# Writing the weighted values of a deformable sampling channel by channel instead of tap by tap

## Chip, cores and metric

One Trainium2 chip, one core. The metric is the device time of one launch in microseconds (us), the median over runs of the same program.

## The reference, cut to what matters

The input is 4 images of 32x32 positions with 64 channels, in float32. The network runs a deformable attention on each image, then an attention over the 1024 positions of the image, then a mixture of two out of eight experts. The change lies in the first part. There, each position has 4 groups of 16 channels, and each group looks at 9 taps that lie at offsets computed from the data. A tap's key and value are mixed from four neighbouring positions (the corners):

```python
out = gather(y0, x0) * (1 - wy_) * (1 - wx_) + gather(y0, x0 + 1) * (1 - wy_) * wx_ \
    + gather(y0 + 1, x0) * wy_ * (1 - wx_) + gather(y0 + 1, x0 + 1) * wy_ * wx_
return out * mask[:, None]
...
attn = jax.nn.softmax(jnp.einsum('bgnc,bgckn->bgnk', qf, ks_), axis=-1)
out = jnp.einsum('bgnk,bgckn->bgnc', attn, vs_)
```

For one position and one group, then, the output's 16 channels are each a sum over 9 taps x 4 corners = 36 products of a weight and a gathered value.

## The kernel before, in words

Positions lie on the 128 partitions, so an image is 8 tiles of 128 positions, and the four images are 32 tiles. For each image the kernel works out keys, values and sampling positions with convolutions (`first_stage` on TensorE, `positions` on VectorE), writes a table of all 2x2 neighbourhoods to memory, and then samples tile by tile. While one image is sampled, other images are in other stages: the first steps of the next ones, `whole` (the mixing of the last tap of each group as matrix products, for images 1 to 3), and the dense attention and experts of the image before. VectorE, ScalarE and TensorE each run one hand-written order of these stages (`turn`), and wait for each other on semaphores.

**Fetching.** GpSimd (POOL, L329 to L341) issues one indirect DMA for each tap of a tile: 36 for each tile of the first image, 32 for the others (their last tap of each group comes another way). That is 8 x 36 + 24 x 32 = 1056 gathers. `nbr` has two slots, so that tile t+2 goes where tile t was: POOL waits for `slot_ready` (L335), which VectorE raises in `fill` (L1072) by copying the tile's row numbers into `slot`, after its last read of that slot.

**Sampling.** `attend` (L1075, VectorE) takes a tile step by step, each step waiting for the one before (`Chain.link`). L1086 copies the queries to PSUM; L1092 waits for the tile's gathers and multiplies the 144 x 16 gathered keys (4 groups x 36 corners, 16 channels) by the query, into `prod`; L1095 sums over the 16 channels, which lie side by side in `prod`; L1097 to L1108 make the softmax, with one exponential on ScalarE (L467); L1111 writes the 144 weights to `wdesk` in PSUM; L1113 multiplies the 144 x 16 gathered values by the weights, into `prod` again; L1115 sums over the 36 corners of each group and channel into `otok`; L1072 releases the slot. `prod` holds 2304 float32 values for each partition. L1113 stores it in the order group, corner, channel, so L1115 reads with a step of 16 values (64 bytes) along the corners that it sums.

**Other lines that the prediction speaks of.** In `positions`, L1035 (VectorE) multiplies two arrays and stores the products 4 values (16 bytes) apart, in `cw`; both of its inputs have a step of 2 values. L1040 and L1041 set parts of `cw` to constants: L1040 in runs of 4 values, L1041 single values 36 values (144 bytes) apart. L1042 reads one input with a step of 2 values. L1133 is a multiplication of 512 values that lie side by side. In `experts`, L1230 multiplies 512 values that lie side by side, and L1234 sums over 8 experts with a step of 64 values (256 bytes). On GpSimd, L316 and L318 set values that lie side by side, L326 single values 32 values (128 bytes) apart.

Of the kernel before, what the change touches and what calls it, by code (L numbers as in the profile page):

```python
# [15 lines left out]
ALU = mybir.AluOpType  # L16
ACT = mybir.ActivationFunctionType
AX = mybir.AxisListType

B, H, W, C = 4, 32, 32, 64  # L20
P = 128
# [3 lines left out]
G, HC, K2 = 4, 16, 9  # L25
GK = G * K2
# [75 lines left out]
def build(nc, x, consts, taps, select, out):  # L102
    ctx = ExitStack()
    with ctx:
# [53 lines left out]
        otok = m.take(P, T * C).rearrange("p (t c) -> p t c", t=T)  # L158
# [8 lines left out]
        prod = m.take(P, GK * 64)  # L167
# [74 lines left out]
        wdesk = desk[:, C:C + 4 * GK].rearrange("p (j k) -> p j k", k=4)  # L242
# [674 lines left out]
        def _(dve):  # L917
            V = nc.vector
# [151 lines left out]
            def fill(h, t):  # L1070

                V.tensor_scalar(slot[:, h, :], idx[:, bass.ds(t, 1), :], 0, None, ALU.add)\  # L1072
                    .then_inc(s["slot_ready"], 1)

            def attend(b, tile):  # L1075

                t, h, pair = b * T + tile, tile % 2, b * (T // 2) + tile // 2
                ch = Chain(dve, s["steps2"], t * S2)
                nb = nbr[:, h, :, :].rearrange("p j (k n) -> p (j k) n", k=4)
                keys = nb[:, :, 0:HC].rearrange("p (g j) c -> p g j c", g=G)  # L1080
                vals = nb[:, :, HC:2 * HC]
                cwt = cw[:, bass.ds(t, 1), :, :]
                mt = msk[:, bass.ds(t, 1), :].to_broadcast([P, G, K2])
                by_g = lambda a: a[:, :].rearrange("p (g j) -> p g j", g=G)

                ch.link(V.tensor_copy(qdesk, qtok[:, bass.ds(t, 1), :].rearrange("p o (g c) -> p (o g) c", g=G)))  # L1086
                if isinstance(b, int) and b == 0:
                    dve.wait_ge(gathered[h], pair * (16 * GK) + 16 * GK)
                else:
                    dve.wait_ge(gathered[h], pair * (16 * len(FETCHED)) + (T // 2) * 16 * NW + 16 * len(FETCHED))  # L1090
                    dve.wait_ge(entry_loaded[h], pair * 16 - (T // 2) * 16 + 16)
                ch.link(V.tensor_tensor(  # L1092
                    prod.rearrange("p (g j c) -> p g j c", g=G, c=HC), keys,
                    qdesk.unsqueeze(2).to_broadcast([P, G, 4 * K2, HC]), ALU.mult))
                ch.link(V.tensor_reduce(kd[:, :, :].rearrange("p j k -> p (j k)"),  # L1095
                                        prod.rearrange("p (j c) -> p j c", c=HC), AX.X, ALU.add))
                ch.link(V.tensor_tensor(kd[:, :, :], kd[:, :, :], cwt, ALU.mult))  # L1097
                ch.link(V.tensor_reduce(sc[:, :], kd[:, :, :], AX.X, ALU.add))
                ch.link(V.tensor_tensor(by_g(sc), by_g(sc), mt, ALU.mult))

                ch.link(V.tensor_reduce(small[:, 192:196], by_g(sc), AX.X, ALU.max))
                V.tensor_tensor(by_g(sc), by_g(sc), small[:, 192:196].unsqueeze(2).to_broadcast([P, G, K2]),  # L1102
                                ALU.subtract).then_inc(s["shifted"], 1)
                dve.wait_ge(s["exp_ready"], t + 1)
                ch.link(V.tensor_reduce(small[:, 196:200], by_g(ex), AX.X, ALU.add))
                ch.link(V.reciprocal(small[:, 196:200], small[:, 196:200]))
                ch.link(V.tensor_tensor(by_g(ex), by_g(ex), mt, ALU.mult))
                ch.link(V.tensor_tensor(by_g(ex), by_g(ex), small[:, 196:200].unsqueeze(2).to_broadcast([P, G, K2]),  # L1108
                                        ALU.mult))

                ch.link(V.tensor_tensor(wdesk, cwt, ex[:, :].unsqueeze(2).to_broadcast([P, GK, 4]), ALU.mult))  # L1111
                pv = prod.rearrange("p (j c) -> p j c", c=HC)
                ch.link(V.tensor_tensor(pv, vals, wdesk.rearrange("p j k -> p (j k)").unsqueeze(2)  # L1113
                                        .to_broadcast([P, 4 * GK, HC]), ALU.mult))
                ch.link(V.tensor_reduce(  # L1115
                    otok[:, tile, :].rearrange("p (g c) -> p g c", g=G),
                    prod.rearrange("p (g j c) -> p g c j", g=G, c=HC), AX.X, ALU.add))
                assert ch.n == S2, ("S2", ch.n)
                if isinstance(b, int) and b == 0 and tile >= T - 2:
                    V.memset(nbr[:, h, K2 - 1::K2, 2 * HC:], 0.0).then_inc(s["cleared"], 1)  # L1120
                    dve.wait_ge(s["cleared"], h + 1)
                fill(h, t + 2)
# [118 lines left out]
            def turn(b, first=None, second=None, third=None):  # L1241
# [3 lines left out]
                for t in range(T):  # L1245
                    image = first if t < 4 else second
                    if image is not None:
                        if t % 4 == 0:
                            ch = Chain(dve, s["steps1"], image * S1 + image - 1)
                        for i in (0, 1):  # L1250
                            if t % 4 < 2:
                                first_steps[2 * (t % 4) + i](image, ch)
                            else:
                                whole((image - 1) * NW + 2 * (t % 4 - 2) + i)
                    if third is not None:

                        h = t - (2 if first is None else 4)
                        if h == -1:
                            stacks(third)
                        if h == 0:  # L1260
                            maxima(third, 0)
                        if 0 <= h < NH - 1:
                            maxima(third, h + 1)
                        if h == NH - 1:
                            routed = route(third)
                    if b is not None:
                        attend(b, t)
                    if third is not None and h == NH - 1:
                        experts(third, *routed)
# [4 lines left out]
            ch = Chain(dve, s["steps1"], 0)  # L1274
# [135 lines left out]
```

## Time and profile before

| | |
|---|---|
| median of 3 runs | 1658.85 us (1656.04 to 1662.89) |
| the profiled execution | 1661.34 us, its span on the core 1659.5 us |
| VectorE (DVE) busy | 1023.1 us, 62% |
| GpSimd (POOL) busy | 1019.2 us, 61% |
| TensorE (PE) busy | 994.6 us, 60% |
| ScalarE (ACT) busy | 433.2 us, 26% |

In the profile, "busy" is time in which an instruction runs on the engine. POOL's time is almost all gathers. The span is the stretch from the program's first to its last instruction on the core; the execution's own time lies 1.8 us above it. A line of a view names an instruction's line in the kernel, its engine and operation, and its tiles as written<-read; most tiles share one large buffer and read as `arena`.

### The profile page before, as it was taken

The numbers are of one execution on the slowest core, as the hardware profiler recorded it, in microseconds if no ns is written. First come the engines' busy times: TensorE is split into PE (matmuls) and PEld (weight loads), VectorE is DVE, ScalarE is ACT, GpSimd is POOL, SyncE is SP. The second block draws the span as 40 slices with busy tenths as digits, with TensorE's granted clock in tenths as the row PEclk, the third lists the DMA queues.
The fourth block names the chain that finished last, engine by engine and source line by source line (L and its number), as shares of the span: only waits on it lengthen the run. The fifth ranks groups of instructions, "written<-read, shape, count | busy, mean of one in ns | idle before, by whom it ended". The sixth has DMA issues, their size and how long they took to land.

```text
span 1659.5 us, 14596 instructions
## 1 busy us (share of the span) xinstructions
PE 994.6 (60%) x4636; PEld 442.4 (27%) x4636; DVE 1023.1 (62%) x1349; ACT 433.2 (26%) x699; POOL 1019.2 (61%) x1071
## 2 busy tenths in 40 slices
PE   2866476758748687555766455750346448307877
PEld 1524242344324542211133211120122113103213
DVE  4335567356662865677577777576447774955637
ACT  2422221323113231323412233310113223004451
POOL 2067777777776577357777777777777777740000
PEclk9977687868679697767875767865556778558797
DMA  3123122132222222111212111222211221210000
GB/s 139 40 69 116 53 59 60 51 115 56 59 57 75 68 62 57 28 43 53 55 50 58 53 54 55 56 56 60 54 52 52 56 55 52 63 30 0 0 0 6
DMA packets 69879, 90.43 MB, mean 54 GB/s; under 512 B 46400, under 2 KB 47424, under 8 KB 69568
## 3 DMA queue, kind: packets, MB, share of 16 engines
q0 software_dynamic: 33792, 69.27, 15.1%
q1 hardware_dynamic: 10880, 17.31, 3.0%
q10 hardware_dynamic: 25152, 3.15, 1.2%
q8 instruction: 30, 0.49, 0.1%
q14 instruction: 25, 0.20, 0.0%
HBM read 76.56 MB, written 13.11 MB: 54 GB/s over the span
## 4 chain that ended last, share of the span: by engine, by line
PE 35%; DVE 30%; POOL 18%; issue 11%; ACT 5%; DMA 1%; DVEq 0%; POOLq 0%; ACTq 0%
POOL arena L338 18%; DVE arena L1115 5%; PE PA L811 4%; PE PA L720 4%; DVE arena L1092 3%; DVE arena L1095 3%; PE PB L832 3%; PE PC L861 3%; DVE arena L1113 3%; DVE arena L1066 3%; PE PA L633 2%; DVE pmax L1171 2%; PE PC L633 2%; PE PB L734 2%; PE PD L708 1%
## 5 line engine op out<-in xcount | busy, mean ns | idle before, releaser
L338 POOL DMA_INDIRECT arena<-neighbourhoods,arena x1056 | 1007.5, 954 | 454.7 <-issue 393.3
L811 PE MATMUL PA<-arena 96*128 96x512 bf16 x256 | 111.5, 456 | 190.6 <-DVE pmax L1171 163.4
L1171 DVE TENSOR_REDUCE pmax<-PA 128x1 f32<-128x512 f32 x256 | 167.4, 688 | 79.9 <-PE PA L811 79.2
L524 ACT ACTIVATE arena<-PC 128x512 f32<-128x512 f32 x256 | 146.6, 596 | 204.0 <-PE PC L861 202.5
L1092 DVE TENSOR_TENSOR arena<-arena,desk 128x2304 f32<-128x2304 f32 x32 | 81.7, 2554 | 101.8 <-DMA arena<-neighbourhoods,arena 84.2
L861 PE MATMUL PC<-arena 99*128 99x512 bf16 x256 | 111.8, 458 | 32.6 <-ACT arena L524 25.7
L1115 DVE TENSOR_REDUCE arena<-arena 128x64 f32<-128x2304 f32 x32 | 128.1, 4002 | 1.1
L595 PE MATMUL PA<-const,arena 128*64 128x128 f32 (+1 forms) x128 | 24.4, 355 | 163.8 <-DVEq L1272 129.1
L1066 DVE TENSOR_TENSOR arena<-PA,arena 128x1024 f32<-128x1024 f32 x48 | 58.8, 1224 | 84.7 <-PE PC L720 70.5
L811 PEld LDWEIGHTS PA<-arena 96*128 96x128 bf16 x256 | 24.9, 101 | 302.6 <-issue 298.7
L467 ACT ACTIVATE arena<-arena 128x36 f32<-128x36 f32 x32 | 7.4, 233 | 350.7 <-DVE arena L1102 350.7
L720 PE MATMUL PA<-arena 32*128 32x512 f32 x192 | 67.4, 784 | 32.0 <-DVE arena L1066 26.4
L832 PE MATMUL PB<-arena 128*32 128x512 f32 x512 | 81.2, 716 | 6.8 <-ACT ov L518 6.2
L607 PE MATMUL PE<-sel,ident 128*128 128x512 bf16 x308 | 83.0, 424 | 0.0
L1113 DVE TENSOR_TENSOR arena<-arena,desk 128x2304 f32<-128x2304 f32 x32 | 81.7, 2553 | 1.3
L1095 DVE TENSOR_REDUCE arena<-arena 128x144 f32<-128x2304 f32 x32 | 81.7, 2553 | 1.1
L633 PE MATMUL PC<-arena,wparts 128*128 128x512 bf16 x216 | 57.1, 427 | 34.0 <-DVE arena L952 22.6
L1191 DVE RECIPROCAL arena<-PA 128x512 f32<-128x512 f32 x8 | 26.8, 3354 | 67.2 <-PE PA L878 67.2
L720 PE MATMUL PC<-arena 32*128 32x512 f32 x192 | 67.4, 783 | 0.0
L708 PE MATMUL PD<-const,arena 128*128 128x128 f32 x192 | 38.7, 364 | 47.3 <-ACT arena L434 43.1
L595 PEld LDWEIGHTS PA<-const,arena 128*64 128x64 f32 (+1 forms) x128 | 17.8, 155 | 174.6 <-issue 173.3
L734 PE MATMUL PB<-arena 128*32 128x512 f32 x384 | 57.2, 671 | 9.3 <-DVE arena L1066 9.3
(239 smaller groups left out, 1585.0 us busy)
## 6 DMA issues: line engine op xcount, KB each, us to landing
arena<-neighbourhoods,arena POOLq DMA_INDIRECT x1056
neighbourhoods<-arena SPq DMA_DIRECT2D x8, 1280.0 KB, 5.6
arena<-taps_in SPq DMA_DIRECT2D x1, 2768.0 KB, 11.8
whole_entries<-arena ACTq DMA_DIRECT2D x12, 128.0 KB, 2.3
arena<-whole_entries ACTq DMA_DIRECT2D x24, 64.0 KB, 2.4
const<-consts_in SPq DMA_DIRECT2D x1, 1084.0 KB, 9.3
y_out<-arena SPq DMA_DIRECT2D x4, 256.0 KB, 2.6
arena<-select_in SPq DMA_DIRECT2D x1, 768.0 KB, 13.1
```

Of the source, the lines that this page charges most:

```text
L338: pool.indirect_dma_start(out=nbr[:, h, j, :], out_offset=None, in_=tables[b], in_offset=bass.IndirectOffsetOnAxis(ap=slot[:, h, j:j + 1], ...
L524: act.activation(PT[:, (u * T + m) % RING, :], t_bank[m % 2], ACT.Exp).then_inc(s["probs_ready"], 1)
L633: pe.matmul(bank, w[:, k, m0:m0 + P], xparts[i // 2][:, 16 * hf + ky:16 * hf + ky + 16, kx:kx + W], start=(k == 0 and i == 0), stop=False)
L720: last = pe.matmul(bank[:, 512 * (r % 2):512 * (r % 2) + 512], pick[rows, P * q:P * q + P], y_hat[n % 2][rows, 512 * hf:512 * hf + 512], s ...
L811: pe.matmul(s_bank[i % 2], qs[0:KS, q:q + P], ks[0:KS, k:k + 512], start=True, stop=True)\
L832: last = pe.matmul(pv_bank[q:q + 32, :], vslot[:, m, u // 2, :], PT[:, (u * T + m) % RING, :], start=(m < 4), stop=(m >= 4))
L861: pe.matmul(t_bank[m % 2], ks[0:KS + 3, k:k + P], qs[0:KS + 3, q:q + 512], start=True, stop=True)\
L1092: ch.link(V.tensor_tensor(prod.rearrange("p (g j c) -> p g j c", g=G, c=HC), keys, qdesk.unsqueeze(2).to_broadcast([P, G, 4 * K2, HC]), AL ...
L1095: ch.link(V.tensor_reduce(kd[:, :, :].rearrange("p j k -> p (j k)"), prod.rearrange("p (j c) -> p j c", c=HC), AX.X, ALU.add))
L1113: ch.link(V.tensor_tensor(pv, vals, wdesk.rearrange("p j k -> p (j k)").unsqueeze(2) .to_broadcast([P, 4 * GK, HC]), ALU.mult))
L1115: ch.link(V.tensor_reduce(otok[:, tile, :].rearrange("p (g c) -> p g c", g=G), prod.rearrange("p (g j c) -> p g c j", g=G, c=HC), AX.X, AL ...
L1171: V.tensor_reduce(pmax[:, i:i + 1], s_bank[i % 2], AX.X, ALU.max).then_inc(s["max_ready"], 1)
```

## The change

L1113 writes the same 2304 products into `prod` in another order: group, channel, corner. It goes through them as before (for each corner its 16 channels), so that neighbouring results are now stored 36 values, 144 bytes, apart. The sum over the corners then reads 2304 values that lie side by side, as 64 runs of 36. The number of instructions, their engines, their waits and the values that they compute stay as they are.

```diff
-                pv = prod.rearrange("p (j c) -> p j c", c=HC)
-                ch.link(V.tensor_tensor(pv, vals, wdesk.rearrange("p j k -> p (j k)").unsqueeze(2)
-                                        .to_broadcast([P, 4 * GK, HC]), ALU.mult))
-                ch.link(V.tensor_reduce(
-                    otok[:, tile, :].rearrange("p (g c) -> p g c", g=G),
-                    prod.rearrange("p (g j c) -> p g c j", g=G, c=HC), AX.X, ALU.add))
+                ch.link(V.tensor_tensor(prod.rearrange("p (g c j) -> p g j c", g=G, c=HC),
+                                        vals.rearrange("p (g j) c -> p g j c", g=G),
+                                        wdesk.rearrange("p (g j) k -> p g (j k)", g=G).unsqueeze(3)
+                                        .to_broadcast([P, G, 4 * K2, HC]), ALU.mult))
+                ch.link(V.tensor_reduce(otok[:, tile, :], prod.rearrange("p (c j) -> p c j", c=G * HC), AX.X, ALU.add))
```

The multiplication is L1112 and the sum L1116 in the changed kernel. Lines further down move up by one.

## Rows read from the trace of the kernel before

**Rows 1.** The page: the span, and busy time by engine.
```profile
span 1659.5 us, 14596 instructions
...
PE 994.6 (60%) x4636; PEld 442.4 (27%) x4636; DVE 1023.1 (62%) x1349; ACT 433.2 (26%) x699; POOL 1019.2 (61%) x1071
```

**Rows 2.** POOL's groups by line: busy us, mean ns; idle before, its releasers.
```profile
L338 POOL DMA_INDIRECT arena<-neighbourhoods,arena x1056 | 1007.5, 954 | 454.7 <-issue 393.3 <-DVE arena L1072 61.5
...
L318 POOL MEMSET arena<- 128x1024 f32 x1 | 0.9, 941 | 0.0
...
L326 POOL MEMSET arena<- 128x32 f32 x1 | 0.2, 156 | 0.1
L316 POOL MEMSET arena<- 128x72 uint32 x1 | 0.1, 148 | 0.0
```

**Rows 3.** POOL's timeline of gathers: start us, us, instruction, idle before it.
```profile
87.35 1.09 POOL L338 DMA_INDIRECT arena<-neighbourhoods,arena  x1 [74.95 <-issue]
...
553.55 0.95 POOL L338 DMA_INDIRECT arena<-neighbourhoods,arena  x1 [22.16 <-DVE arena L1072]
...
696.28 0.94 POOL L338 DMA_INDIRECT arena<-neighbourhoods,arena  x1 [22.21 <-DVE arena L1072]
...
911.38 0.94 POOL L338 DMA_INDIRECT arena<-neighbourhoods,arena  x1 [0.79 <-DVE arena L1072]
...
1112.99 0.94 POOL L338 DMA_INDIRECT arena<-neighbourhoods,arena  x1 [0.30 <-issue]
...
1473.74 0.94 POOL L338 DMA_INDIRECT arena<-neighbourhoods,arena  x1 [0.30 <-issue]
```

**Rows 4.** DVE's timeline: two waits for gathers, and one release of a slot.
```profile
365.44 2.55 DVE L1092 TENSOR_TENSOR arena<-arena,desk 128x2304 f32<-128x2304 f32 x1 [4.24 <-DMA arena<-neighbourhoods,arena]
...
1111.97 0.18 DVE L1072 TENSOR_SCALAR arena<-arena 128x36 uint32 x1 [0.17 <-DVE arena L1115]
...
1476.25 2.56 DVE L1092 TENSOR_TENSOR arena<-arena,desk 128x2304 f32<-128x2304 f32 x1 [17.02 <-DMA arena<-neighbourhoods,arena]
```

**Rows 5.** The chain that ended last: L1115, 365 to 911 us, first and last of 8.
```profile
424.93 4.07 DVE arena L1115
...
865.76 4.00 DVE arena L1115
```

**Rows 6.** DVE's groups by line and shape: busy us, mean ns; idle before.
```profile
L1115 DVE TENSOR_REDUCE arena<-arena 128x64 f32<-128x2304 f32 x32 | 128.1, 4002 | 1.1
...
L1113 DVE TENSOR_TENSOR arena<-arena,desk 128x2304 f32<-128x2304 f32 x32 | 81.7, 2553 | 1.3
L1095 DVE TENSOR_REDUCE arena<-arena 128x144 f32<-128x2304 f32 x32 | 81.7, 2553 | 1.1
...
L1234 DVE TENSOR_REDUCE arena<-arena 128x256 f32<-128x2048 f32 x8 | 28.8, 3602 | 0.3
...
L1035 DVE TENSOR_TENSOR arena<-arena 128x256 f32<-128x256 f32 x12 | 6.1, 636 | 0.1
...
L1133 DVE TENSOR_TENSOR arena<-arena,small 128x512 f32<-128x512 f32 x8 | 5.5, 692 | 0.3
...
L1040 DVE MEMSET arena<- 128x128 f32 x3 | 0.5, 165 | 0.0
...
L1041 DVE MEMSET arena<- 128x32 f32 x3 | 0.3, 85 | 0.0
```

**Rows 7.** DVE's timeline: instructions that follow each other without a wait.
```profile
158.60 2.03 DVE L1035 TENSOR_TENSOR arena<-arena 128x256 f32<-128x256 f32 x4
...
160.83 0.42 DVE L1042 SCALAR_TENSOR_TENSOR arena<-arena,const 128x288 f32<-128x288 f32 x1
160.85 0.09 DVE L1041 MEMSET arena<- 128x32 f32 x1
...
870.48 1.28 DVE L1230 TENSOR_TENSOR arena<-PC,arena 128x512 f32<-128x512 f32 x2
```

## The prediction

> **What bounds the kernel now.** I read the page first, then the gathers on POOL, then VectorE's waits, then the chain, and last the single instructions that resemble the changed ones.
>
> No engine is full: DVE is busy 62% of the span, POOL 61%, PE 60% [rows 1]. An average hides which of them sets the pace where, so the next view is POOL's. A gather is busy 0.94 us with 0.30 us of its own between two, so one starts every 1.25 us, and a tile of 32 takes 40 us. The gathers run from 87.35 us to 1473.74 us [rows 3]; 1056 x 1.25 = 1320 us of these 1386 are POOL's own pace. What is left is mostly waiting for VectorE to release a slot, 61.5 us in total [rows 2], and it lies in one place: the first long gap ends at 553.55, the last short one at 911.38 [rows 3]. So there are three stretches. From 87 to 531 us POOL never pauses and paces the sampling. From 531 to 911 us POOL waits for L1072, thus for VectorE. From 911 us to the last gather POOL again never pauses, and behind that gather VectorE, which had waited 17.02 us for it, has one tile to sample [rows 4] before the last image's attention runs out to 1659.5 us.
>
> VectorE last waits for a gather before the second stretch at 365.44 us, counting L1092 the sixth tile (tile 5, from 0) [rows 4]. The release that starts the gathers of tile 18 at 911.38 us comes at the end of tile 16. So tiles 5 to 16, twelve of them, lie between POOL's two stretches, and a change of VectorE's time per tile shifts everything behind by at most twelve times itself. Part of it lies beside TensorE's and ScalarE's work: the chain passes through 8 of these 12 L1115s [rows 5]. Tile 31, after the last gather, counts once in full. The factor from a change per tile to the end is therefore **between 9 and 13**. The other tiles, 19 in all, lie beside POOL's gathers and count nothing, as long as the slots still come in time. The cover is thinnest at tile 23: its slot is released at 1111.97 us [rows 4] and its first gather starts at 1112.99 us [rows 3], 1.0 us later.
>
> **The change, part by part.** Nothing is added, removed or put elsewhere, and no wait moves; two instructions of each tile change their access pattern.
>
> First, what side-by-side data costs. L1133 takes 692 ns for 512 values and L1113 takes 2553 ns for 2304 [rows 6]: 1861 / 1792 = 1.04 ns a value and 160 ns fixed.
>
> *The sum, L1115.* It takes 4002 ns for 2304 values 64 bytes apart: (4002 - 160) / 2304 = 1.67 ns a value. L1234, with steps of 256 bytes, gives (3602 - 160) / 2048 = 1.68 ns [rows 6]. So the step costs 0.63 ns a value whatever its length. Changed, the sum reads 2304 values side by side as L1095 does, and that takes 2553 ns [rows 6]. It writes 64 results, where L1095 writes 144. Saved: 4002 - 2553 = 1449 ns a tile, and 32 x 1.45 = 46 us of VectorE. This part I am sure of.
>
> *The multiplication, L1113.* Its reads keep their order, and its stores go from side by side to 144 bytes apart. No row shows 2304 stores like that. The nearest in kind is L1035: a VectorE multiplication of float32 in the same buffer that stores 16 bytes apart. It takes 636 ns for 256 values [rows 6], where 160 + 256 x 1.04 = 426 ns would do. Read as a whole instruction, a store costs (636 - 160) / 256 = 1.86 ns. The fixed part need not be the same, so I also read it by starts: four in a row take 2.03 us, hence (2.03 - 0.64) / 3 = 0.465 us from start to start. Two L1230s of 512 values take 1.28 us, one of them 0.68, so they start 0.60 us apart, which is 0.07 us over 512 x 1.04 [rows 7]. A store then costs (0.465 - 0.07) / 256 = 1.55 ns. L1035 also reads both inputs with a step of 2 values, which could be to blame instead. But L1042 reads one input so and takes 0.42 us for 288 values [rows 7], no more than 160 + 288 x 1.04 = 460 ns. So I put the cost on the stores. **I take 1.66 ns**, inside 1.55 to 1.86 and the same as a stepped read costs. L1112 is then 160 + 2304 x 1.66 = 3985 ns.
>
> The lower bound is a store that costs nothing extra, 1.04 ns. A row speaks for it: L1041 sets 32 values just 144 bytes apart in 85 ns, and L1040 128 values in runs of four in 165 ns [rows 6], 80 / 96 = 0.83 ns a value for both. I give it less weight, because 32 values are few, so that its record may close before the last of them is stored, and because that record (160.85, 0.09 us) lies inside that of the next instruction (160.83, 0.42 us) [rows 7], so it shows little of when the stores were done. The upper bound is POOL's: L318 and L316 give (941 - 148) / 952 = 0.83 ns a value and 88 ns fixed, and L326, with 32 values 128 bytes apart, takes 156 ns [rows 2], (156 - 88) / 32 = 2.1 ns a store.
>
> The page "VectorE: DVE Perf Modes" of the Trainium skill (section "Mode 1× (REGULAR) — the baseline") says that this mode, one result a cycle, takes float32 and odd steps alike. By it L1112 would stay at 2553 ns, and the rival with free stores below would come true; for reads the measured L1115 differs from it by 1449 ns. The page "SBUF — State Buffer" (section "Specifications (TRN2)") speaks against the change: accesses that stay within one 16-byte line run at full rate, and each one that crosses to a new line pays. By it a store 144 bytes from the last pays as the stepped read did, which L1035 supports.
>
> **The sum.** Per tile 3985 + 2553 = 6538 ns now, against 2553 + 4002 = 6555 ns: 17 ns less. Times 13 that is 0.2 us: nothing. With 1.55 ns it is 271 ns less a tile, at most 13 x 0.27 = 3.5 us; with 1.86 ns 443 ns more, at most 5.8 us. The profiled execution took 1661.34 us, 2.5 us over the median of the runs shown (1658.85 us), inside their spread. The sum leaves it at 1661.1 us, and by the median I predict **1659 us**, in itself 1655 to 1665. The cost has only changed hands, from the read side of the sum to the write side of the product. A difference under 0.5% (8.3 us) is about what a measurement of this kernel can't tell from no change.
>
> **The rivals.**
>
> *Stores are free (faster).* L1112 stays at 2553 ns, and a tile saves 1449 ns. Between 9 and 13 times that is 13.0 to 18.8 us: 1640 to 1646 us by the median, with POOL's gaps before 911 us shorter by as much. L1041 speaks for it, L1035 against. It needs a store of at most 1.27 ns (9 tiles) to 1.39 ns (13) to be faster by over 0.5%.
>
> *Stores are free and the gathers hide it.* Were VectorE's share of the middle stretch replaced by another wait, for instance for TensorE's products, only tile 31 would count: 1.4 us, 1657 us. POOL's pauseless stretches speak for it; the gaps that L1072 ends, and the 8 L1115s in the chain, against.
>
> *A store far apart costs more than a read (slower).* At POOL's 2.1 ns, L1112 takes 160 + 2304 x 2.1 = 4998 ns, 996 ns more a tile than the two take now together. That is 9 to 13 us. The cover of 1.0 us at tile 23 also goes: tiles 17 to 21 add five times 1.0, of which 4 come through to POOL. So 1668 to 1676 us, 1670 in the middle. It is decided by the price of a store: over 1.95 ns with all 13 tiles counted, over 2.07 ns with 9, it is slower by over 0.5%. For it speaks L326, and that 1.86 ns is one way to read L1035; against it, that reads cost the same at 64 and 256 bytes, so that a longer step alone need not be dearer.
>
> **How the numbers follow.** The forecast has 0.60, free stores 0.22, free but hidden 0.04, dear stores 0.14. Faster by over 0.5%: 0.22. Within 0.5%: 0.60 + 0.04 = 0.64. Slower: 0.14. The range leaves out the dear stores and the last of the gain: it goes from 1642 us, inside the free stores' 1640 to 1646, up to 1665 us, the forecast at 1.86 ns a store.
>
> **What would show it.** L1112 near 3.99 us (3.73 to 4.45) and L1116 at 2.55 us, together 6.5 us as before; POOL's first long gap still about 22 us long; VectorE's busy time unchanged within 15 us. If L1112 shows 2.55 us, the price of the store was wrong, and VectorE's busy time falls by 46 us. If L1112 shows 5.0 us, VectorE is busy 32 us longer and POOL waits more for L1072. If L1116 isn't at 2.55 us, the part that I was sure of is wrong.

## The result, and the profile after

In the comparison that was made first, the changed kernel took 1676.26 us (median of 4 runs, 1668.36 to 1680.20) against 1660.15 us before: a ratio of 1.009, 95% interval 1.006 to 1.012. That is slower, and outside the range of the prediction. Twice more, with 12 runs of it each, the ratio came out at 1.0032 (1.0000 to 1.0063) and 1.0021 (0.9984 to 1.0058). So the change makes the kernel slower, but by less than the first comparison says. How both can be true is in the section on why.

The profiled execution of the changed kernel took 1674.05 us, its span 1672.2 us. The groups of VectorE in it that answer to [rows 6], by line and shape:

```profile
L1112 DVE TENSOR_TENSOR arena<-arena,desk 128x2304 f32<-128x2304 f32 x32 | 135.1, 4223 | 1.3 <-DVE desk L1111 0.2
...
L1095 DVE TENSOR_REDUCE arena<-arena 128x144 f32<-128x2304 f32 x32 | 81.7, 2553 | 1.1
L1116 DVE TENSOR_REDUCE arena<-arena 128x64 f32<-128x2304 f32 x32 | 81.7, 2553 | 1.1
```

The sum went from 4002 to 2553 ns, the same as L1095, and the product from 2553 to 4223 ns. Together they take 6776 ns, 221 ns more than before. The view of that one line gives the spread of the 32 products, minimum/median/maximum:

```profile
L1112 DVE TENSOR_TENSOR arena<-arena,desk x32: 4197/4204/4278, 147.9 to 1495.8; 128x2304 f32<-128x2304 f32 x32
```

By the medians (before, 2553 and 3994 ns) it is 210 ns a tile. Thirteen tiles of that are 2.7 us; the spans differ by 12.7 us. Where the rest is, the gathers show. These lines of POOL's timeline are four of the six that wait for a slot longer than the usual 0.30 us, and answer to [rows 3]:

```profile
553.33 0.94 POOL L338 DMA_INDIRECT arena<-neighbourhoods,arena  x1 [21.15 <-DVE arena L1072]
...
701.55 0.94 POOL L338 DMA_INDIRECT arena<-neighbourhoods,arena  x1 [28.06 <-DVE arena L1072]
...
918.64 0.94 POOL L338 DMA_INDIRECT arena<-neighbourhoods,arena  x1 [0.86 <-DVE arena L1072]
...
1124.36 0.94 POOL L338 DMA_INDIRECT arena<-neighbourhoods,arena  x1 [4.20 <-DVE arena L1072]
```

Tile 10's gathers start where they did (553.3 us). Tile 13's start 5.3 us later than before, tile 18's 7.3 us, and at tile 23, where there was no wait, there is one of 4.2 us. Five microseconds come in between tiles 10 and 13, in one piece. The view by stretches, for the stretch from tile 10's L1092 to tile 11's, gives for before and for the changed kernel (busy time of PE, PEld, DVE, ACT and POOL with their instructions, then TensorE's granted clock, the DMA share and GB/s):

```profile
612.60:680.60 68.00, 50.78 (x269) 22.78 (x269) 39.24 (x38) 17.50 (x24) 46.63 (x49) 0.82 0.23 57
```

```profile
612.50:685.70 73.20, 61.56 (x269) 29.07 (x264) 39.54 (x37) 17.72 (x24) 46.28 (x49) 0.70 0.22 53
```

VectorE is as busy as before (39.2 and 39.5 us), but TensorE needs 61.6 us for the same 269 matmuls where it needed 50.8. The granted clock is 0.70 of full speed instead of 0.82; that is a mean between its two levels, 0.5 (1.2 GHz) and 1.0 (2.4 GHz). A second profile of the same changed kernel has 0.78 and 70.7 us there:

```profile
609.70:680.40 70.70, 53.08 (x269) 23.44 (x265) 39.53 (x38) 17.51 (x24) 46.23 (x49) 0.78 0.21 54
```

And a second profile of before (e12) has 73.1 us there, at the same 0.70 as the first of the change:

```profile
613.09:686.19 73.10, 61.38 (x268) 29.04 (x268) 39.27 (x37) 17.72 (x24) 46.29 (x49) 0.70 0.22 53
```

So this piece changes from one execution to the next without any change of the code, and its 5 us are not the change's.

### The profile page after: what moved, and what is told of

Its sections match the earlier page's. It is cut to its first block, busy times and chain, and to the rows that moved or that the text cites. A ratio compares the mean times of both kernels' runs of the same rounds, so it can differ in the third digit from the quotient of the medians.

```text
span 1672.2 us, 14596 instructions
## 1 busy us (share of the span) xinstructions
PE 1009.6 (60%) x4636; PEld 448.7 (27%) x4636; DVE 1029.9 (62%) x1349; ACT 433.7 (26%) x699; POOL 1017.1 (61%) x1071
## 4 chain that ended last, share of the span: by engine, by line
PE 34%; DVE 29%; POOL 21%; issue 10%; ACT 5%; DMA 1%; DVEq 0%; POOLq 0%; ACTq 0%
POOL arena L338 20%; DVE arena L1112 4%; PE PA L720 4%; PE PB L832 3%; PE PA L811 3%; DVE arena L1092 3%; DVE arena L1095 3%; PE PC L861 3%; DVE arena L1066 3%; DVE arena L1116 2%; PE PA L633 2%; PE PC L633 2%; DVE pmax L1170 2%; PE PB L734 2%; PE PA L665 1%
## 5 line engine op out<-in xcount | busy, mean ns | idle before, releaser
L1092 DVE TENSOR_TENSOR arena<-arena,desk 128x2304 f32<-128x2304 f32 x32 | 81.7, 2554 | 100.7 <-DMA arena<-neighbourhoods,arena 82.9
L1112 DVE TENSOR_TENSOR arena<-arena,desk 128x2304 f32<-128x2304 f32 x32 | 135.1, 4223 | 1.3 <-DVE desk L1111 0.2
L1095 DVE TENSOR_REDUCE arena<-arena 128x144 f32<-128x2304 f32 x32 | 81.7, 2553 | 1.1
L1116 DVE TENSOR_REDUCE arena<-arena 128x64 f32<-128x2304 f32 x32 | 81.7, 2553 | 1.1
```

The lines of the kernel that those rows point to most:

```text
L1092: ch.link(V.tensor_tensor(prod.rearrange("p (g j c) -> p g j c", g=G, c=HC), keys, qdesk.unsqueeze(2).to_broadcast([P, G, 4 * K2, HC]), AL ...
L1112: ch.link(V.tensor_tensor(prod.rearrange("p (g c j) -> p g j c", g=G, c=HC), vals.rearrange("p (g j) c -> p g j c", g=G), wdesk.rearrange( ...
L1116: ch.link(V.tensor_reduce(otok[:, tile, :], prod.rearrange("p (c j) -> p c j", c=G * HC), AX.X, ALU.add))
```

## The experiments

Each timed kernel ran beside runs of before on the same chip. Four such comparisons held 98 runs of before, and e12 has 12 more: they lie between 1653.4 and 1677.3 us, and the time goes along with the mean granted clock (0.730 to 0.746). The four runs of before in the first comparison are not among them, as their clocks are not on record. A straight line through the runs of all timed kernels, with one slope for all and an offset for each kernel, falls by 10.9 us (standard error 0.4) for each 0.01 of clock; the offsets are the column "at equal clock", with one standard error. An offset leaves out what an edit does to the mean clock itself: e4 and e6 ran at 0.734 and 0.732 on average, before at 0.739, and their mean times lie 28 us above before's. And two kernels with the same mean clock can have it low in different stretches. The column "VectorE" is the median change of the time from L1092's start to L1072's start over tiles 0 to 15, from the timeline.

| kernel | runs | VectorE, us a tile | ratio to before (95%) | at equal clock, us |
|---|---|---|---|---|
| the change: first, e1, e13 | 28 | +0.25 | 1.009 (1.006 to 1.012); 1.0032 (1.0000 to 1.0063); 1.0021 (0.9984 to 1.0058) | +4.8 ± 0.5 |
| one delay: e2, e14 | 24 | +0.24 | 1.0003 (0.9977 to 1.0029); 1.0014 (0.9984 to 1.0044) | +1.9 ± 0.5 |
| sum alone: e3 | 7 | -1.45 | 0.9917 (0.9886 to 0.9949) | -12.7 ± 0.9 |
| stores alone: e4 | 6 | +1.69 | 1.0150 (1.0114 to 1.0186) | +22.2 ± 1.0 |
| seven delays: e6 | 6 | +1.57 | 1.0175 (1.0141 to 1.0208) | +20.2 ± 1.1 |
| the change, early release: e7 | 12 | | 1.0008 (0.9984 to 1.0033) | +1.6 ± 0.7 |
| pairs: e8 | 12 | -1.26 | 0.9933 (0.9909 to 0.9957) | -13.1 ± 0.7 |
| the change, 192 bytes apart: e9 | 12 | +0.07 | 0.9997 (0.9979 to 1.0015) | -1.6 ± 0.7 |
| pairs, early release: e10 | 6 | | 0.9932 (0.9913 to 0.9950) | -13.0 ± 1.0 |
| before, early release: e11 | 12 | | 0.9993 (0.9972 to 1.0014) | -4.1 ± 0.7 |
| before against itself: e12 | 12 | 0 | 1.0008 (0.9985 to 1.0031) | counted with before |

My theory after the first result (theory 1): the stores cost 0.2 us a tile, and the rest is TensorE's granted clock. The rivals: the stepped stores slow other work beside them (theory 2), or 0.2 us a tile counts far more often than 13 times (theory 3). Later texts also use these numbers for narrower theories, and say which.

**e1: the change again.** No edit.

> The changed kernel once more, beside the next three on one chip. All theories: the ratio of before comes out near 1.009 (1.006 to 1.012) again. The extra time is five to eight times what 13 tiles of 0.2 us would add (2.6 us); theory 1 puts the rest on TensorE's granted clock, so the slower runs among these should be those with the lower mean clock (0.730 to 0.738 so far, against 0.744 in the profiled run of before).

Measured: 1.0032 (1.0000 to 1.0063), a third of the first comparison's excess, which no theory had expected. What theory 1 says of the clock came out: its 12 runs go from 1662.07 us at 0.746 to 1680.46 us at 0.731.

**e2: the delay without the stores.**

```diff
                 ch.link(V.tensor_tensor(wdesk, cwt, ex[:, :].unsqueeze(2).to_broadcast([P, GK, 4]), ALU.mult))
+                for _ in range(1):
+                    ch.link(V.tensor_reduce(small[:, 192:196], by_g(ex), AX.X, ALU.max))
```

> Before, with one more small VectorE instruction in each tile between L1111 and L1113 (a maximum over 36 values, about 0.19 us, 0.23 us from start to start; its result is used by nothing): the delay of the change without its stores. Theory 1 (a shift of VectorE by 0.2 us a tile is enough, because TensorE's granted clock then falls in other places): the same kind of result as the change, 1.004 to 1.012, with a mean clock below 0.744. Theory 2 (the stepped stores slow the other engines' work in the buffer): 1.000 to 1.002, at the clock of before. Theory 3 (0.2 us a tile counts in more than 13 tiles, or several times): 1.008 to 1.013, at the clock of before.

Measured: 1.0003 (0.9977 to 1.0029). That is inside theory 2's range and below theory 1's 1.004 to 1.012. At equal clock it is 1.9 us more, over e2 and e14 together. A delay of the change's length doesn't explain all of the change's 4.8 us, and theory 3 falls.

**e3: the sum alone.** It reads side by side, and the products are stored as before, so it adds up other products than the reference.

```diff
-                    otok[:, tile, :].rearrange("p (g c) -> p g c", g=G),
-                    prod.rearrange("p (g j c) -> p g c j", g=G, c=HC), AX.X, ALU.add))
+                ch.link(V.tensor_reduce(otok[:, tile, :], prod.rearrange("p (c j) -> p c j", c=G * HC), AX.X, ALU.add))
```

> Before, with the sum alone changed: it reads 36 values side by side for each result, while the products are stored as before, so that it adds up other products than the reference. L1115 falls from 4.00 to 2.55 us, 1.45 us a tile. Theory 1: 9 to 13 tiles count, 13 to 19 us less (0.989 to 0.992), plus or minus up to 8 us by where TensorE's clock then falls. Theory 3: clearly more than 19 us less. If the gathers hid the sampling: 1.4 us less (0.999).

Measured: 12.7 us less at equal clock, 8.8 times the 1.45 us of a tile. So VectorE's time per tile counts about 9 times where it gets less, at the lower end of 9 to 13 within its error, and the gathers don't hide it.

**e4: the stores alone.** Products stored 144 bytes apart as in the change; the sum reads with the old step, and so adds up other products than the reference.

```diff
-                ch.link(V.tensor_tensor(pv, vals, wdesk.rearrange("p j k -> p (j k)").unsqueeze(2)
-                                        .to_broadcast([P, 4 * GK, HC]), ALU.mult))
+                ch.link(V.tensor_tensor(prod.rearrange("p (g c j) -> p g j c", g=G, c=HC),
+                                        vals.rearrange("p (g j) c -> p g j c", g=G),
+                                        wdesk.rearrange("p (g j) k -> p g (j k)", g=G).unsqueeze(3)
+                                        .to_broadcast([P, G, 4 * K2, HC]), ALU.mult))
```

> Before, with the product's stores alone changed to 144 bytes apart; the sum reads as before, so that it adds up other products than the reference. L1112 at 4.20 us, the sum at 4.00 us, 1.65 us a tile more than before. Theory 1: 9 to 13 tiles and up to 6 us at tile 23, 15 to 28 us, plus or minus up to 8 us (1.005 to 1.021). Theory 2: at least 10 us above that, and matmuls or gathers beside the stores longer than before. Theory 3: more than 30 us.

Measured: 22.2 us more at equal clock. POOL's timeline shows what becomes of tile 23's gathers when VectorE is late:

```profile
1141.27 0.94 POOL L338 DMA_INDIRECT arena<-neighbourhoods,arena  x1 [6.89 <-DVE arena L1072]
```

A wait of 6.9 us there, a little over the 6 us expected; nine tiles of 1.69 us would make the other 15. 22 us is inside what theory 1 said.

**e6: the same delay without stepped stores.** As e2, with `range(7)`.

> Before, with seven of the small VectorE instructions in each tile between L1111 and L1113 (about 1.6 us a tile): the delay of the kernel with the product's stores alone changed, without a stepped store. Theory 1 (only VectorE's time counts): the same as that run, 19 to 25 us over before at equal granted clock (1.012 to 1.019). Theory 2 (stepped stores also slow work beside them): 5 us or more below that run.

Measured: 20.2 us more at equal clock with 1.57 us a tile, against 22.2 us with 1.69 us. Per microsecond of VectorE's time that is 12.9 and 13.1. Large delays cost what they cost whether they store or not, so theory 2 has nothing left to explain here.

**e5: the prices by themselves.** A program of its own, VectorE alone, every instruction waiting for the one before. It computes nothing of the reference.

> A program of its own that computes nothing of the reference: VectorE alone, one instruction after the other, 512 values at a time, first stored with steps of 1, 2, 3, 4, 8, 16, 32, 36 and 64 values, then read with steps, constants, sums, and the two changed instructions as they are. If the price of a store depends only on whether it falls into the 16 bytes of the one before (theory 1): 692 ns up to a step of 2, and about 160 + 512 x 1.75 = 1056 ns for every step from 4 on. If it grows with the step (theory 2): L1035's 1.55 to 1.86 ns at a step of 4 and 1.75 or more at 36. If L1035's price came from its reads (theory 3): the store with a step of 4 and inputs side by side takes clearly less than 1000 ns, and two stepped reads with a store side by side as much. The constants 36 values apart: 160 ns less than the multiplication if they pay like it, about 58 + 512 x 0.83 = 485 ns if they don't. The product as before 2553 ns and the changed one 4204 ns. The pairs (one group of four, 576 values, stored as pairs side by side): 160 + 576 x 1.04 = 759 ns if two stores to the same place are enough, up to 1170 ns if not.

Its groups by line and shape. L59 to L67 multiply 512 values and store them 1, 2, 3, 4, 8, 16, 32, 36 and 64 values apart. L69 reads both inputs with a step of 2, L70 one with a step of 4, and L72 does as L1035 does: both inputs with a step of 2, stored 4 apart. L74 to L76 set constants: 512 side by side, then 512 and 32 values 36 apart. L81 and L82 sum 512 values that lie 16 and 36 apart. L86 and L88 are the sum of before and the product of the change. L92 is one group's product in pairs, L96 the sum over pairs.

```profile
L59 DVE TENSOR_TENSOR dst<-src 128x512 f32<-128x512 f32 x2 | 1.4, 692 | 0.1
L60 DVE TENSOR_TENSOR dst<-src 128x512 f32<-128x512 f32 x2 | 1.4, 693 | 0.1
L61 DVE TENSOR_TENSOR dst<-src 128x512 f32<-128x512 f32 x2 | 1.7, 844 | 0.1
L62 DVE TENSOR_TENSOR dst<-src 128x512 f32<-128x512 f32 x2 | 2.1, 1064 | 0.1
L63 DVE TENSOR_TENSOR dst<-src 128x512 f32<-128x512 f32 x2 | 2.2, 1077 | 0.1
L64 DVE TENSOR_TENSOR dst<-src 128x512 f32<-128x512 f32 x2 | 2.0, 1022 | 0.1
L65 DVE TENSOR_TENSOR dst<-src 128x512 f32<-128x512 f32 x2 | 2.1, 1027 | 0.1
L66 DVE TENSOR_TENSOR dst<-src 128x512 f32<-128x512 f32 x2 | 2.1, 1062 | 0.1
L67 DVE TENSOR_TENSOR dst<-src 128x512 f32<-128x512 f32 x2 | 2.0, 1024 | 0.1
L69 DVE TENSOR_TENSOR dst<-src 128x512 f32<-128x512 f32 x2 | 1.4, 692 | 0.1
L70 DVE TENSOR_TENSOR dst<-src 128x512 f32<-128x512 f32 x2 | 2.1, 1057 | 0.1
...
L72 DVE TENSOR_TENSOR dst<-src 128x512 f32<-128x512 f32 x2 | 2.2, 1080 | 0.1
L74 DVE MEMSET dst<- 128x512 f32 x2 | 1.0, 485 | 0.3 <-DVE dst L72 0.3
L75 DVE MEMSET dst<- 128x512 f32 x2 | 1.0, 485 | 1.1 <-DVE dst L74 1.1
L76 DVE MEMSET dst<- 128x32 f32 x2 | 0.2, 85 | 0.2
...
L81 DVE TENSOR_REDUCE side<-dst 128x64 f32<-128x512 f32 x2 | 2.0, 1004 | 0.1
L82 DVE TENSOR_REDUCE side<-dst 128x64 f32<-128x512 f32 x2 | 2.1, 1048 | 0.1
...
L86 DVE TENSOR_REDUCE side<-dst 128x64 f32<-128x2304 f32 x2 | 8.0, 3992 | 0.1
L88 DVE TENSOR_TENSOR dst<-src,desk 128x2304 f32<-128x2304 f32 x2 | 8.4, 4202 | 0.1
...
L92 DVE TENSOR_TENSOR dst<-src,desk 128x576 f32<-128x576 f32 x2 | 1.5, 754 | 0.1
L96 DVE TENSOR_REDUCE side<-dst 128x64 f32<-128x2304 f32 x2 | 5.1, 2552 | 0.1
```

Three things follow. First, the step of a store costs by itself: stepped reads of 2 values are free (L69), and stores 16 bytes apart cost 1064 ns with inputs side by side (L62), so L1035's price came from its stores. Second, the price isn't one price. Steps of 64, 128 and 256 bytes (L64, L65, L67) cost (1024 - 160) / 512 = 1.69 ns a store, steps of 16 and 144 bytes (L62, L66) 1.76 ns, a step of 32 bytes (L63) 1.79 ns; reads behave alike (L81, L82: 1.65 and 1.73 ns). Before, the sum read with a step of 64 bytes; the change stores with 144. That 0.08 to 0.09 ns, 2304 times, is the 0.2 us. Third, two values close together are enough for the full rate: a step of 2 values costs nothing, in stores (L60) or in reads (L69, L96), and neither do pairs side by side (L92). Constants take as long 144 bytes apart as side by side (L75, L74); the idle 1.1 us before L75 lies behind those side by side.

**e9: the change with 192 bytes between channels.** The buffer grows to 64 x 48 values.

```diff
-        prod = m.take(P, GK * 64)
+        wide_prod = arena[0:P, m.at:m.at + G * HC * 48]
+        prod = m.take(P, G * HC * 48 - 12)[:, 0:GK * 64]
...
-                ch.link(V.tensor_tensor(prod.rearrange("p (g c j) -> p g j c", g=G, c=HC),
+                ch.link(V.tensor_tensor(wide_prod.rearrange("p (g c j) -> p g j c", g=G, c=HC)[:, :, 0:4 * K2],
```

> The changed kernel with each channel's corners 48 values (192 bytes) apart instead of 36 (144 bytes): the sum still reads 36 side by side. In the price table steps of 64, 128 and 256 bytes stored 512 values in 1022 to 1027 ns and steps of 16 and 144 bytes in 1062 to 1064 ns. Theory 1 (a step that is a multiple of 64 bytes is cheaper by 0.08 ns a store, and 0.2 us a tile is what the change loses): the product at 4.00 us instead of 4.20, no wait of the gathers at tile 23 beyond that of before, and at equal granted clock within 2 us of before (0.998 to 1.002). Theory 2 (something else in the changed kernel costs 5 us): 4 to 7 us over before as the change.

Measured: 0.9997, 1.6 us below before at equal clock, as theory 1 said. One part of it missed: in the profile the gathers wait 1.52 us at tile 23, where before shows no wait. Its product takes 4040 ns by mean:

```profile
L1113 DVE TENSOR_TENSOR arena<-arena,desk 128x2304 f32<-128x2304 f32 x32 | 129.3, 4040 | 1.3 <-DVE desk L1112 0.2
...
L1117 DVE TENSOR_REDUCE arena<-arena 128x64 f32<-128x2304 f32 x32 | 81.7, 2553 | 1.1
```

This is the change as the prediction had thought of it: stores and reads at one price, and no difference. With the 0.2 us the 4.8 us are gone too, so the new order of the products by itself doesn't cost them.

**e7: the change, the slot released before the sum.** The sum reads only `prod`, so `fill` can come ahead of it.

```diff
+                fill(h, t + 2)
                 ch.link(V.tensor_reduce(otok[:, tile, :], prod.rearrange("p (c j) -> p c j", c=G * HC), AX.X, ALU.add))
                 assert ch.n == S2, ("S2", ch.n)
...
-                fill(h, t + 2)
```

> The changed kernel, with the release of the slot put ahead of the sum, which reads only the products: each slot comes free 2.55 us earlier. Theory 1 (of the 5 us that the change costs at equal clock, about 2 are 0.2 us in 9 to 13 tiles, and about 3 the wait of the gathers for tile 23's slot): that wait (4.2 and 3.0 us in the two profiles of the change) goes down by 2.6 us, and the start of the last pauseless stretch of gathers comes 2.6 us earlier, so 3 to 5 us less than the change: 0.998 to 1.002 of before. If the wait at tile 23 doesn't matter: at most 2.6 us less than the change.

Measured: 1.0008, 3.2 us below the change at equal clock, and no wait at tile 23 in its profile. That fits theory 1, though 3.2 us by itself could also be mostly the earlier start.

**e11: before, with the early release.** The same edit in the kernel before.

> Before, with the release alone put ahead of the sum, 4.0 us earlier in each tile; VectorE's own time is unchanged. The start of the last pauseless stretch of gathers comes up to 4 us earlier and nothing else moves: 2 to 4 us less at equal clock (0.998 to 0.999). If VectorE, not the gathers, set the pace behind it: no difference.

Measured: 0.9993, which the interval can't tell from 1; at equal clock 4.1 us less. In its profile the gathers wait for a release at tile 17 (5.59 us) and once more at tile 23 (1.48 us), and from there they run without a pause to the end. Not all of the gain need lie there: the stretch behind the last gather takes 183.9 us, in the two profiles of before 185.8 and 186.7 us, and nothing here shows why.

**e8: pairs.** Pairs of channels side by side, one multiplication for each group, of which only the last is waited for:

```diff
+                for g in range(G):
+                    one = V.tensor_tensor(
+                        prod.rearrange("p (g d j e) -> p g j d e", g=G, d=HC // 2, e=2)[:, g],
+                        vals.rearrange("p (g j) (d e) -> p g j d e", g=G, e=2)[:, g],
+                        wdesk.rearrange("p (g j) k -> p g (j k)", g=G)[:, g].unsqueeze(2).unsqueeze(3)
+                        .to_broadcast([P, 4 * K2, HC // 2, 2]), ALU.mult)
...
-                    prod.rearrange("p (g j c) -> p g c j", g=G, c=HC), AX.X, ALU.add))
+                    prod.rearrange("p (x j e) -> p x e j", x=G * HC // 2, e=2), AX.X, ALU.add))
```

> The products stored in pairs: group, pair of channels, corner, channel of the pair, so that two successive stores lie side by side (8 bytes), and the sum reads with a step of 2 values; one multiplication for each of the 4 groups. If a pair is stored and a step of 2 is read at full rate: products 4 x 576 x 1.04 + about 0.5 us for three more starts = 2.9 us, sum 2.55 us, 1.1 us a tile less than before, 9 to 13 times that: 10 to 14 us less (0.991 to 0.994). If pairs pay as single stores do: products 4.3 to 4.7 us, sum 2.55 us, 0.3 to 0.7 us a tile more: 1.002 to 1.006.

Measured: 0.9933 (0.9909 to 0.9957), 13.1 us less at equal clock. This is faster than both kernels. Its two groups:

```profile
L1113 DVE TENSOR_TENSOR arena<-arena,desk 128x576 f32<-128x576 f32 x128 | 87.9, 749 | 1.1
...
L1123 DVE TENSOR_REDUCE arena<-arena 128x64 f32<-128x2304 f32 x32 | 81.7, 2553 | 1.1
```

The whole product costs 87.9 us where it cost 81.7, and the sum 81.7 us where it cost 128.1 [rows 6].

**e10: pairs with the early release.** Both edits.

> The pairs, with the release of the slot put ahead of the sum, 2.55 us earlier in each tile. If the start of the last pauseless stretch of gathers is set by a release, the 13 us of the pairs become 15 to 16 us (0.990 to 0.992 of before at equal clock). If the releases come early enough already: 13 us as without it.

Measured: 0.9932, 13.0 us less at equal clock. The 2 to 3 us more that the release should have brought didn't come, within an error of 1.2 us for the difference. The gathers still wait for tile 17's release, 3.40 us in the profile of e8 and 3.31 us in this one, so the releases are not early enough already; why the gain is missing stays open.

**e12: before against itself.** No edit.

> The kernel before against itself: no edit. All theories: 1.000, with the same spread of 1656 to 1677 us along with a mean granted clock of 0.745 to 0.732. It shows what the comparison can tell.

Measured: 1.0008 (0.9985 to 1.0031), 1653.39 to 1673.49 us. Twelve runs against 28 can't tell 0.2% from nothing.

**e13 and e14: the change and the one delay side by side.** The kernels of e1 and e2 again.

> The changed kernel a third time. It stood 5.5 us (+-0.7) over before at equal granted clock. Theory 1 (0.2 us a tile, 9 to 13 tiles, and the wait at tile 23): 2 to 6 us. Theory 2 (the stepped stores cost something beside VectorE's time): 5 us or more, and at least 2 us above the next kernel.

> Before with the one small VectorE instruction a tile (0.23 us) again, beside the change on one chip. It stood 2.5 us (+-0.8) over before at equal granted clock. Theory 1: the same as the change within 2 us. Theory 2: at least 2 us below the change.

Measured: 1.0021 and 1.0014; at equal clock they stand 4.1 ± 0.8 and 1.3 ± 0.7 us over their own 23 runs of before. So the change costs about 2.8 us (error 0.9) more than a delay of its length, a second time. By what was written down this speaks for theory 2, though 4.1 us is less than its 5 us or more, and 2.8 us isn't clear of theory 1's 2 us. The stretches say where. The first line of each pair runs from tile 17's release to tile 18's, the second from tile 16's to tile 21's, for before, for the change (first profile) and for e2:

```profile
936.60:986.10 49.50, 27.30 (x105) 9.30 (x105) 39.49 (x61) 16.90 (x31) 37.48 (x40) 0.71 0.20 55
910.25:1111.97 201.72, 117.62 (x470) 40.06 (x468) 144.32 (x204) 60.22 (x104) 152.48 (x161) 0.74 0.20 54
```

```profile
944.00:996.00 52.00, 29.87 (x105) 9.85 (x105) 40.02 (x60) 17.01 (x31) 39.51 (x42) 0.66 0.21 55
917.68:1123.40 205.72, 121.45 (x469) 40.63 (x468) 145.58 (x205) 60.31 (x104) 153.17 (x161) 0.72 0.20 54
```

```profile
943.70:993.60 49.90, 27.60 (x105) 9.32 (x105) 39.92 (x61) 16.90 (x31) 37.71 (x41) 0.71 0.18 54
917.28:1120.83 203.55, 119.80 (x469) 40.49 (x468) 145.12 (x210) 60.20 (x104) 153.27 (x161) 0.73 0.19 54
```

In the first of the two stretches the change has a granted clock of 0.66, TensorE needs 2.6 us longer than before for the same 105 matmuls, and the stretch is 2.5 us longer; the delay keeps 0.71 and 49.9 us. VectorE's own time is the same in both (40.0 and 39.9 us). All three profiles of the change have 0.66 or 0.67 there, with 52.0, 50.9 and 52.0 us. But one of two profiles of before has 0.67 as well, with 50.7 us, so this stretch alone decides little.

Over all five tiles the three kernels differ in every profile: 201.7 and 202.4 us for before, 203.6 and 202.7 us for the delay, 205.7, 205.1 and 205.7 us for the change. VectorE is busy at most 0.6 us longer in the change than in the delay, TensorE 1.3 to 2.3 us longer, at 0.72 instead of 0.73. At tile 23, behind these tiles, the gathers wait 3.0 to 4.2 us in the change, 1.9 and 0.8 us in the delay. And e9, which stores with a step too, takes 203.0 us. So what the change costs over the delay arises mostly in these five tiles and goes along with TensorE's clock; that stepped stores as such slow the work beside them isn't seen. That the clock is the cause, and why it would fall there more often with the change than with the delay, stays open.

## Why the prediction was wrong

**What bounds the kernel** held for before. In the change the third stretch is not without a pause, as tile 23 waits there. The factor was tried from both sides: 8.8 from e3 where VectorE gets faster, about 13 from e4 and e6 where it gets slower, with tile 23's wait in it.

**The sum at 2553 ns** held to the nanosecond.

**The price of a store** is the term that was mis-sized. I took 1.66 ns, because stepped reads cost that, and got "17 ns less". Measured: (4204 - 160) / 2304 = 1.755 ns, so that a tile takes 210 ns more by the medians. The price lies inside my 1.55 to 1.86, but the choice of the middle was made on a wrong reason. The reads that I set it equal to had steps of 64 and 256 bytes, both multiples of 64, and I concluded that the length of the step doesn't matter; e5 shows that a step of 144 bytes costs 0.08 ns more than one of 64. The page "SBUF — State Buffer" of the Trainium skill (section "Specifications (TRN2)") asks for two accesses to a 16-byte line for the full rate. The trace agrees: 693 ns for 512 stores at 8 bytes, 1064 at 16. The page "VectorE: DVE Perf Modes" of the Trainium skill (section "Mode 1× (REGULAR) — the baseline") says that float32 and odd strides all work in this mode of one result a cycle. In e5 that rate doesn't hold for every step: 1062 ns at 144 bytes against 692 ns side by side.

**What 0.2 us a tile costs** was counted too low. I used tile 23's cover of 1.0 us only for the slower rival, and there is no such cover. I had counted from the start of the release to the start of the gather. A gather that does wait for its release starts 0.96 to 0.98 us after the release's start, as tile 17's in before:

```profile
869.79 0.18 DVE L1072 TENSOR_SCALAR arena<-arena 128x36 uint32<-128x36 uint32 x1
```

```profile
870.75 0.94 POOL L338 DMA_INDIRECT arena<-neighbourhoods,arena  x1 [3.40 <-DVE arena L1072]
```

Tile 23's gather starts 1.02 us after its release's, so what it has to spare is 0.06 us at most, and a delay in tiles 17 to 21 comes through to POOL at once. Five tiles of 0.2 us are 1 us, and the change's five tiles take some 2.4 us more than the delay's, along with TensorE's lower clock. That gives a wait of 3.0 to 4.2 us at tile 23, where before it showed none. With 9 tiles of 0.2 us, 1.8 us, it would make 4.5 to 5.7 us once the 0.3 us that POOL always takes is off, against 4.8 ± 0.5 measured. The profiles show the wait, but not the 1.8 us: tile 18's gathers start 0.1 us earlier, 0.8 us later and 5.9 us later in the three profiles of the change than in the profile of before with the nearest mean clock, too scattered to tell.

**The base** was the largest miss. I took the three runs shown, 1656.04 to 1662.89 us, as this kernel's spread, and moved their median by the sum. The 110 later runs lie between 1653.4 and 1677.3 us, with a mean of 1664.5, and go along with TensorE's mean granted clock, 10.9 us for each 0.01. The first four runs of the change had clocks of 0.735, 0.730, 0.738 and 0.730; of before at that time only the profiled run's is on record, 0.744. If the others were like it, the means differ by 0.01, which is 11 us, and with the 4.8 us of the change that is the 16 us that the first comparison saw: an estimate, but later comparisons saw a third of that excess and less. My range held nothing for this. The before profile could have warned me: in the 40 slices of its page the granted clock lies between 0.5 and over 0.9, and 995 us of TensorE's work lie under it.

**The rivals.** "Dear stores" has the right sign and, in the first comparison, nearly the right time (up to 1676 us), but by luck: L1112 takes 4.2 us, not 5.0. "Free stores" fell with L1112, and the row that spoke for it, L1041, is true only of constants (L75 in e5).

## What to carry to other kernels

A step moved from the read of a sum to the write of the product before it buys nothing: VectorE pays for it on either side, and here a little more at 144 bytes than at 64. Where a layout must serve a writer and a reader that go through it in different orders, let two float32 values stay side by side: both then ran at full rate here, and 46 us of VectorE's work in the sums went for 6 us more in the products. And before a range is set, look at how the granted clock of TensorE varies over stretches and runs: here the time of one kernel goes along with it by 1% (17 us from 0.746 to 0.730), over three times what the edit does.

## What the runs showed of the hardware that I had not expected

- A VectorE store or read whose step is 16 or 144 bytes takes 1.73 to 1.77 ns a value, with 64, 128 or 256 bytes 1.65 to 1.69 ns, and with 8 bytes 1.04 ns (stores: L60, L62, L64 to L67; reads: L70, L81, L82, L96 of e5). A store with a step of 32 bytes takes 1.79 ns (L63). A step of 12 bytes lies between: 844 ns for 512 stores. Other steps were not tried in e5; e9's 192 bytes gave 1.68 ns.
- Setting constants on VectorE costs 0.83 ns a value, (485 - 85) / 480, and 512 of them take 485 ns both side by side and 144 bytes apart, so such a row says nothing about a multiplication's stores.
- The same program, run again and again on one core, has a mean granted TensorE clock between 0.730 and 0.746, and its time goes along with it.
